# Cross attention with key tiles in pairs, and sums one pair behind across batches

**Trace summary.** The page is one execution under the profiler, slowest core; times in us unless marked ns, Lnnn a source line. Parts: engine busy times, 40 slices in busy tenths (PEclk is TensorE's granted clock), DMA queues, the critical chain, the costliest instruction groups (busy, mean ns, idle before and its releaser), DMA issues.

```text
span 1022.8 us, 22662 instructions
## 1 busy us (share of the span) xinstructions
PE 884.3 (86%) x9792; PEld 528.3 (52%) x9792; DVE 621.7 (61%) x1163; ACT 506.9 (50%) x710; POOL 435.5 (43%) x280
## 2 busy tenths in 40 slices
PE   3677688697799999997888999999879799999996
PEld 1444453453266666664434666666445156666663
DVE  5766637637777777723547676675254766776632
ACT  1244423250255555555432667766445247666662
POOL 4525224465458888540614344344024143444100
PEclk9867778999699999999996999999999879999998
DMA  5555442100113332240111222125010102232200
GB/s 171 216 171 153 132 168 101 27 20 19 27 32 81 88 88 53 60 182 17 30 32 43 78 77 77 47 58 191 32 46 1 45 32 77 79 95 65 54 2 10
DMA packets 33163, 76.12 MB, mean 74 GB/s; under 512 B 5576, under 2 KB 17960, under 8 KB 32424
## 3 DMA queue, kind: packets, MB, share of 16 engines
q1 hardware_dynamic: 31912, 68.53, 23.7%
q0 software_dynamic: 1152, 6.14, 1.6%
HBM read 40.64 MB, written 6.37 MB: 46 GB/s over the span
## 4 chain that ended last, share of the span: by engine, by line
PE 59%; DVE 25%; ACT 8%; DMA 3%; issue 3%; DVEq 0%; SPq 0%
PE ps L747 11%; DVE partmax L1344 11%; PE ps L758 8%; PE ps L715 6%; PE ps L429 4%; DMA val<-in_ctxN 3%; PE ps L431 3%; PE ps L430 3%; ACT probT L1044 2%; DVE kl L1331 2%; PE ps L762 2%; PE ps L552 2%; ACT qdst L1037 1%; PE ps L855 1%; PE ps L601 1%
## 5 line engine op out<-in xcount | busy, mean ns | idle before, releaser
L1344 DVE TENSOR_REDUCE partmax<-ps 128x1 f32<-128x500 f32 x504 | 307.6, 670 | 78.2 <-PE ps L715 74.1
L1044 ACT ACTIVATE probT<-ps 125x896 f32<-125x896 f32 x288 | 264.1, 917 | 157.3 <-PE ps L747 155.2
L747 PE MATMUL ps<-qdst,kst 97*125 97x224 f16 x1152 | 173.2, 273 | 2.3 <-issue 2.3
L758 PE MATMUL ps<-probT,val 125*32 125x168 f32 x2304 | 146.2, 319 | 4.4 <-ACT probT L1044 4.4
L715 PE MATMUL ps<-kh,qdh 64*128 64x500 f16 (+1 forms) x504 | 134.8, 407 | 11.1 <-DVE partmax L1344 7.9
L747 PEld LDWEIGHTS ps<-qdst,kst 97*125 97x125 f16 x1152 | 112.2, 137 | 24.6 <-issue 3.7
L1547 POOL TENSOR_TENSOR qdh<-mask,qh 128x896 f16<-128x896 f16 x24 | 45.1, 1880 | 176.6 <-PE ps L715 136.6
L762 PE MATMUL ps<-probT,val 125*32 125x56 f32 x2304 | 85.1, 213 | 0.0
L758 PEld LDWEIGHTS ps<-probT,val 125*32 125x32 f32 x2304 | 48.9, 108 | 68.7 <-issue 47.7
L762 PEld LDWEIGHTS ps<-probT,val 125*32 125x32 f32 x2304 | 78.1, 110 | 7.5
L1573 POOL TENSOR_TENSOR qsl<-mask,ql 128x896 f16<-128x896 f16 x24 | 45.9, 1911 | 78.8 <-ACT probT L995 78.6
(11 more groups left out here) (271 smaller groups left out, 1449.2 us busy)
## 6 DMA issues: line engine op xcount, KB each, us to landing
ctx<-in_ctxT SPq DMA_DIRECT2D x24, 750.0 KB, 5.7
kst<-kh SPq DMA_DIRECT2D x192, 93.8 KB, 2.2
kst<-kl SPq DMA_DIRECT2D x96, 93.8 KB, 2.2
val<-in_ctxN SPq DMA_DIRECT2D x8, 750.0 KB
normed_context<-ropek POOLq DMA_DIRECT2D x8, 750.0 KB, 4.5
ctx<-normed_context SPq DMA_DIRECT2D x8, 750.0 KB, 4.2
wb<-in_w SPq DMA_DIRECT2D x1, 2053.5 KB, 15.7
wa<-in_w SPq DMA_DIRECT2D x1, 1932.0 KB, 11.3
```

Of the source, the lines that this page charges most:

```text
L747: last = mm(ps[0:KP, 2 * (kt % 2) + j // 2, (j % 2) * GQ:(j % 2 + 1) * GQ], kst[e][:, j, kt * KP:(kt + 1) * KP], qdst[e][:, j, :, :].rearr ...
L758: mm(ps[32 * t:32 * t + 32, 4, 0:3 * NQ], val[e][:, kt, 3 * VC * t:3 * VC * t + 32], probT[:, kt % PTS, 3 * NQ * t:3 * NQ * (t + 1)], star ...
L1044: A(probT[:, kt % PTS, :].rearrange("p (s c) -> p s c", s=2), ps[0:KP, 2 * (kt % 2):2 * (kt % 2) + 2, 0:2 * GQ], ACT.Exp, scale=SCALE).the ...
L1344: nc.vector.tensor_reduce(partmax[:, u * CH + chunk:u * CH + chunk + 1], ps[:, 8 - RING + r % RING, 0:NC], AX.X, ALU.max).then_inc(m_read, 1)
```

**Timings so far.**

| what | value |
|---|---|
| median of 3 runs | 1030.37 us (1030.03 to 1038.86) |
| the profiled execution | 1024.67 us, span 1022.8 us |
| busy, share of the span | PE 86%, DVE 61%, ACT 50%, POOL 43% |
| chain that ended last | PE 59%, DVE 25%, ACT 8%, DMA 3%, issue 3% |
| mean granted TensorE clock | 0.924 of full speed |
| one batch of cross attention, layer 1 | 23.71 us (GpSimd's write of qdst at 330.57 us to the next at 354.27 us) |
| one batch of cross attention, layer 3 | 22.46 us (the same write at 893.13 us and at 915.59 us) |

**Reference program.**

```python
k = context @ k_w.T              # 8 x 1500 x 128; layer 1: _rope(k), layers 2 and 3: + bias
v = context @ v_w.T
scores = jnp.einsum('bqhd,bkhd->bhqk', q, k) * scale
w = jax.nn.softmax(scores, axis=-1)
out = jnp.einsum('bhqk,bkhd->bqhd', w, v)
x = x + out.reshape(B, L, 128) @ ca_out_w.T
```

**Modification.**

- TensorE issues two score tiles in a row, then a part of the side work, then the two sum tiles of the pair before, then more side work. The sums of a batch's last pair are issued within the first pair of the next batch; only the last batch of a layer finishes its own.
- ScalarE takes both exponentials of a pair before the evacuations of V and K of that pair. An evacuation of V waits until the sums that read the old values are done.
- The side work is laid out anew: the keys come at slots 6, 8 and 11 (layers 2 and 3), or 6 to 11 (layer 1). In layers 2 and 3 VectorE instead of ScalarE copies the turned maxima. VectorE keeps the low half of the keys.
- The masked high queries go to two buffers (`qsh`) in place of one, so that GpSimd no longer waits for the maxima to finish with it; GpSimd splits the context ahead of spreading the queries, and casts it with a copy in place of a multiply by one.
- VectorE copies a batch's sums after the first slot of the next batch.

```diff
@@ -76,7 +76,8 @@
-UNITS = [[0, 4, 1, 5, 3, 2, 6], [0, 4, 3, 1, 5, 2, 6], [3, 0, 4, 1, 5, 2, 6]]
+MAXIMA = [(0, 0), (0, 4), (0, 1), (0, 5), (0, 3), (0, 2), (0, 6), (1, 0), (1, 4), (1, 3), (1, 1), (1, 5), (1, 2), (1, 6), (2, 3),
+          (2, 0), (2, 4), (2, 1), (2, 5), (2, 2), (2, 6)]
@@ -106,9 +107,8 @@
 def side_work(rotary):
-    keys = [["K", "R"]] * 3 if rotary else [["K"]] * 3
-    slots = [list(s) for s in ("MMV", "MMM", "MMV", "MMM", "MMV", "MMM", "MM", "MM", "MM")]
-    slots += [list(keys[0]), ["T", "T"], keys[1] + keys[2]]
+    tail = ("MMK", "MMR", "MMK", "R", "TTK", "R") if rotary else ("MMK", "MM", "MMK", "", "TT", "K")
+    slots = [list(s) for s in ("MMV", "MMM", "MMV", "MMM", "MMV", "MMM") + tail]
     seen, at, ring = {}, 0, []
@@ -191,7 +191,6 @@
         mask3 = sb("mask3", [96, HG, NQ], F16)
-        qdh = sb("qdh", [P, NH, NQ], F16)
         qdst = [sb(f"qdst{e}", [PK, NST, HG, NQ], F16) for e in range(2)]
@@ -659,18 +658,15 @@
+            def k_gone(layer, n, i):
+
+                pe.wait_ge(kl_ready, n.count(CH, i + 1))
+
             def wait_ring(layer, g, r, held):
                 if held is None:
-                    if r >= RING:
-                        return
-                    kind, i = SIDE[layer][1][r]
-                    n = g.plus(1)
-                    if kind == "T":
-                        return
-                else:
-                    kind, i = held
-                    n = g.plus(2)
+                    held, g = SIDE[layer][1][r], g.plus(-1)
+                kind, i = held
                 if kind == "M":
@@ -678,9 +674,9 @@
                 elif layer == 1:
-                    pe.wait_ge(k_read, n.count(2 * CH, 2 * i + (2 if kind == "R" else 1)))
+                    pe.wait_ge(k_read, g.plus(2).count(2 * CH, 2 * i + (2 if kind == "R" else 1)))
                 else:
-                    pe.wait_ge(kl_ready, n.count(CH, i + 1))
+                    k_gone(layer, g.plus(2), i)
@@ -705,13 +701,13 @@
-                chunk, u = i // U, UNITS[i // U][i % U]
+                chunk, u = MAXIMA[i]
                 if i == 0:
                     pe.wait_ge(qdh_ready, n.count(1, 1))
-                if i % U == 0:
+                if i == 0 or MAXIMA[i - 1][0] < chunk:
                     pe.wait_ge(kh_ready, n.count(CH, chunk + 1))
                 dims = slice(0, P) if u == 3 else slice(0, P // 2) if u < 3 else slice(P // 2, P)
-                rows = qdh[:, :, :].rearrange("p h q -> p (h q)")[dims, u * P:(u + 1) * P]
+                rows = qsh[n.parity][:, :, :].rearrange("p h q -> p (h q)")[dims, u * P:(u + 1) * P]
                 mm(ps[:, ring(r), 0:NC], rows, kh[n.parity][dims, chunk * NC:(chunk + 1) * NC], start=True, stop=True).then_inc(m_sum, 1)
@@ -741,7 +737,7 @@
                     pe.wait_ge(kst_loaded[e], g.paired(16 * 3 * NST, 16 * 3 * NST))
-                if kt >= 2:
+                if g.count(KT, kt - 1) > 0:
                     pe.wait_ge(exp_done, g.count(KT, kt - 1))
@@ -763,29 +759,34 @@
+            def beside(layer, g, slot, kinds, earlier):
+
+                for kind, i, r, held in SIDE[layer][0][slot]:
+                    if kind in kinds:
+                        side_piece(layer, g, kind, i, r, held, kinds)
+                if earlier and 1 <= slot <= 2 * NBLK:
+                    if slot == 1:
+                        pe.wait_ge(o_copied, g.count(1, 1))
+                    k, name, at, signal = (slot - 1, "total", 5, o_total) if slot <= NBLK else (slot - 1 - NBLK, "own", 6, o_whole)
+                    last = mm(ps[:, at, 0:EARLY.stop], c(name)[:, k * P:(k + 1) * P], osums[:, k, EARLY], start=k == 0, stop=k == NBLK - 1)
+                    if k == NBLK - 1:
+                        last.then_inc(signal, 1)
+
             def cross_batch(layer, g, kinds, earlier=False):
-                for kt in range(KT):
-                    score_tile(layer, g, kt)
-                    if earlier and kt == 0:
-                        pe.wait_ge(o_copied, g.count(1, 1))
-                    if earlier and kt < NBLK:
-
-                        last = mm(ps[:, 5, 0:EARLY.stop], c("total")[:, kt * P:(kt + 1) * P], osums[:, kt, EARLY], start=kt == 0, stop=kt == NBLK - 1)
-                        if kt == NBLK - 1:
-                            last.then_inc(o_total, 1)
-                    elif earlier and kt < 2 * NBLK:
-                        k = kt - NBLK
-                        last = mm(ps[:, 6, 0:EARLY.stop], c("own")[:, k * P:(k + 1) * P], osums[:, k, EARLY], start=k == 0, stop=k == NBLK - 1)
-                        if k == NBLK - 1:
-                            last.then_inc(o_whole, 1)
-                    if kt == KT - 1:
-                        sum_tile(layer, g, kt - 1)
-                    for kind, i, r, held in SIDE[layer][0][kt]:
-                        if kind in kinds:
-                            side_piece(layer, g, kind, i, r, held, kinds)
-                    if 0 < kt < KT - 1:
-                        sum_tile(layer, g, kt - 1)
-                sum_tile(layer, g, KT - 1)
+                for pair in range(KT // 2):
+                    score_tile(layer, g, 2 * pair)
+                    score_tile(layer, g, 2 * pair + 1)
+                    beside(layer, g, 2 * pair, kinds, earlier)
+                    if pair:
+                        sum_tile(layer, g, 2 * pair - 2)
+                        sum_tile(layer, g, 2 * pair - 1)
+                    elif g.base % NB:
+                        sum_tile(layer, g.plus(-1), KT - 2)
+                        sum_tile(layer, g.plus(-1), KT - 1)
+                    beside(layer, g, 2 * pair + 1, kinds, earlier)
+                if earlier:
+                    sum_tile(layer, g, KT - 2)
+                    sum_tile(layer, g, KT - 1)
@@ -1019,13 +1020,18 @@
                     return
+                cols = slice(i * NC, (i + 1) * NC)
                 act.wait_ge(k_sum, n.count(CH, i + 1))
-                r = i if n.base % NB < 2 else [p[2] for s in SIDE[layer][0] for p in s if p[:2] == ("K", i)][0]
-                A(kh[n.parity][:, i * NC:(i + 1) * NC], ps[:, 8 - RING + r % RING, 0:NC], ACT.Identity, bias=w(layer, "ca_kb")).then_inc(kh_ready, 1)
+                bank = i
+                if n.base % NB >= 2:
+                    bank = [p[2] for s in SIDE[layer][0] for p in s if p[:2] == ("K", i)][0] % RING
+                A(kh[n.parity][:, cols], ps[:, 8 - RING + bank, 0:NC], ACT.Identity, bias=w(layer, "ca_kb")).then_inc(kh_ready, 1)
...
                 act.wait_ge(v_sum, n.count(CH, p + 1))
+                if n.base >= 2:
+                    act.wait_ge(av_sum, n.count(KT, -KT))
                 heads = val[n.parity][:, 4 * p:4 * p + 4, 0:NH * VC].rearrange("p t (h c) -> p t h c", c=VC)
@@ -1037,18 +1043,20 @@
             def cross_batch(layer, g, kinds):
-                for kt in range(KT):
-                    act.wait_ge(st_sum, g.count(KT, kt + 1))
-                    if kt >= PTS:
-                        act.wait_ge(av_sum, g.count(KT, kt + 1 - PTS))
-                    A(probT[:, kt % PTS, :].rearrange("p (s c) -> p s c", s=2), ps[0:KP, 2 * (kt % 2):2 * (kt % 2) + 2, 0:2 * GQ], ACT.Exp, scale=SCALE).then_inc(exp_done, 1)
-                    for kind, i, r, _ in SIDE[layer][0][kt]:
-                        if kind not in kinds:
-                            continue
+                for pair in range(KT // 2):
+                    evacuate = [piece for slot in SIDE[layer][0][2 * pair:2 * pair + 2] for piece in slot if piece[0] in kinds]
+                    for kt in (2 * pair, 2 * pair + 1):
+                        act.wait_ge(st_sum, g.count(KT, kt + 1))
+                        if g.count(KT, kt + 1 - PTS) > 0:
+                            act.wait_ge(av_sum, g.count(KT, kt + 1 - PTS))
+                        A(probT[:, kt % PTS, :].rearrange("p (s c) -> p s c", s=2), ps[0:KP, 2 * (kt % 2):2 * (kt % 2) + 2, 0:2 * GQ], ACT.Exp, scale=SCALE).then_inc(exp_done, 1)
+                        if layer == 1 and kt % 2 == 0:
+                            for kind, i, r, _ in evacuate:
+                                if kind == "T":
+                                    take_maxima(layer, g.plus(1), i, r)
+                    for kind, i, r, _ in evacuate:
                         if kind == "V":
                             take_values(layer, g.plus(1), i, r)
-                        elif kind == "T":
-                            take_maxima(layer, g.plus(1), i, r)
                         elif kind == "K":
@@ -1347,8 +1355,19 @@
+            def take_maxima(layer, n, half, r):
+
+                dve.wait_ge(t_sum, n.count(2, half + 1))
+                cols = slice(4 * half * P, min(HQ, 4 * half * P + 4 * P))
+                row = qdst[n.parity][96:97, :, :, :].rearrange("p j h q -> p (j h q)")
+                nc.vector.tensor_copy(row[:, cols], ps[96:97, 8 - RING + r % RING, 0:cols.stop - cols.start]).then_inc(t_read, 1)
+
+            def copy_sums_of(g):
```

(28 more changed lines are left out.)

**Forecast.** TensorE was taken to set the time in steady cross attention; 20 us from layers 2 and 3, 11 us from layer 1 and about 1 us for each of three last batches made 34 us saved: 996 us, range 976 to 1020.

**After the run.** The edit saved 0.61% of the run time.

The changed kernel takes 1026.93 us (median of 20 runs, 1023.58 to 1031.81), the kernel before 1032.28 us (median of 20): a ratio of 0.9939, with a 95% interval of 0.9915 to 0.9962. The changed kernel is faster by 0.6%, not by the 3.3% of the prediction.

What follows compares the result with a forecast made beforehand.

Steps and rivals of the forecast that it cites:

- The turns: TensorE in cross attention: four shape turns for two tiles instead of six, saving about 0.27 us a pair.
- What the pairs bring to a whole batch: Cross attention: 1.4 us kept a batch in layers 2 and 3, 1.6 us in layer 1.
- The wait for the last exponential: End of a cross attention batch: the last sums' wait for the last exponential, 0.41 us, goes too.
- The limit by maxima: First three pairs of a batch: five maxima, 3.35 us of VectorE each, become the limit with three banks.
- The rival of the prediction: Three key thirds: late high half delays VectorE and ring about 1.3 us each, 55 us, near 1050 us; slower chance 0.08.
- TensorE's busy time: Steady cross attention, layer 3: TensorE sets the time, 21.7 us busy in a batch of 22.4 us.

**Why the prediction was wrong: the new slots were charged with nothing.**

The prediction forecast 996 us, 34 us less, and 1026.93 us was measured, 5.4 us less by the medians (ratio 0.9939, 0.9915 to 0.9962).

**The main cause.** The change holds two opposite things. Taking tiles in pairs, with the rest of the change, is worth 3.3%; laying the projections of the keys into slots that still carry maxima gives 2.7 points of it back. With the table of side work alone put back to that of the kernel before, the changed kernel took 1000.97 us, a ratio of 0.9665 (0.9613 to 0.9717). With the new table alone in the kernel before, it took 1051.52 us, a ratio of 1.020 (1.0132 to 1.0267). In a batch of layer 1 the new table costs 1.9 us with pairs and 2.5 us without, in a batch of layer 3 0.85 and 0.54 us. The prediction took the new table for a mere move of work and had no term for it, which is to put it at nothing without a reason; that is the step that failed.

**How the new slots cost.** Four kinds of side work share a ring of three PSUM banks, in a fixed order: M, a block of scores whose row maximum VectorE takes; V, a projection of values; K and, in layer 1, its rotated twin R, projections of keys. A batch walks through twelve slots, one for each tile of keys. TensorE goes through its list in order, and so does VectorE, which reads each block of maxima in about 0.6 us (the profile gives 0.67 us for the duration of one, but starts in a row are 0.6 us apart). A key projection that comes while reductions are behind must wait for its bank, and holds up the sums and scores behind it. The loss sits where the keys were moved to: slots 0 to 5 take the same time with either table (to 0.02 us a pair), slots 6 to 11 take 12.72 us with the new and 10.80 us with the old in layer 1, and 9.76 and 8.90 us in layer 3. Over four batches of layer 1, TensorE's weight loads waited 13.3 us for VectorE in the ring with the new slots and 5.1 us with the old, and in layer 3 they waited 9.2 and 5.1 us for reductions. In layer 1 half of the loss has a second source: VectorE takes K and R in one step at K's place, but R is now made one slot later, so VectorE stands for it (1.10 us, then 0.89 us in the next such step) while finished blocks of maxima wait behind it. With R taken at R's own place a batch fell from 24.40 to 23.35 us. The Trainium skill, in TensorE: Matmul & The Clock Gate, section "Architectural detail: the array is 16× 32×32, not 1× 128×128", says that ScalarE and VectorE are strictly first in, first out; the trace agrees for VectorE, which stood those 1.10 us, part of them in front of ready work: with the maxima put ahead of R it stood 0.36 us there.

**The turns: right in kind, a little too low in size.** The prediction held that TensorE pays for each turn from one shape of matmul to another, and took 0.27 us saved a pair. Two score tiles in a row took 0.87 us (0.91 us in the last two pairs of a batch) against 1.06 us apart, two sum tiles 0.90 us against 1.04, so 0.29 to 0.33 us a pair. What the pairs bring to a whole batch, once the slots are set aside, was taken somewhat too high: 1.6 and 1.4 us were forecast, 1.22 us in layer 1 and 1.10 us in layer 3 were measured. For the kernel the forecast 34 us stand against 3.3% (2.8 to 3.9%) in time, or 27 us over the three cross attentions in the traces (632.1 to 604.8 us). That these are so near is in part luck, as the next two points show.

**The wait for the last exponential cost nothing.** The prediction counted as a further gain that the last sums of a batch wait 0.41 us for their exponential. In the kernel before this is idle time of the weight loads alone (layer 3):

```profile
913.14 0.92 ACT L1044 ACTIVATE probT<-ps 125x896 f32<-125x896 f32 x1
...
914.09 0.37 PE L431 MATMUL ps<-ctxh,kvl 128*128 128x500 f16 x1
914.39 0.16 PEld L758 LDWEIGHTS ps<-probT,val 125*32 125x32 f32 x8 [0.41 <-ACT probT L1044]
```

The exponential ends at 914.06 us, before TensorE starts its last K matmul (L431), and the sums (L758) start 0.30 us after that matmul. At 910.05 us the same 0.41 us stand behind another K, put down to issue. So the term was nothing.

**The limit by maxima: seen, but sized by busy time instead of by the loop.** The prediction put 3.35 us of VectorE's work against each of the first three pairs, which carry five blocks of maxima and a V. What binds there is a loop through both engines, to be read in the changed kernel's timeline of layer 3 (start us, us; L428 begins V, L754 the sums, L711 is M):

```profile
900.35 0.27 PE L428 MATMUL ps<-kvh,ctxh 128*125 128x128 f16 x1
...
901.18 0.49 PE L754 MATMUL ps<-probT,val 125*32 125x168 f32 x8
...
902.09 0.70 PE L711 MATMUL ps<-kh,qsh 64*128 64x500 f16 x3
902.51 3.02 DVE L1352 TENSOR_REDUCE partmax<-ps 128x1 f32<-128x500 f32 x5 [0.88 <-PE ps L711]
...
904.41 0.27 PE L428 MATMUL ps<-kvh,ctxh 128*125 128x128 f16 x1 [0.20 <-DVE partmax L1352]
```

V takes 0.83 us, two sum tiles 0.91 us, the first M is there for VectorE 0.42 us later, its three reductions take 1.81 us, and 0.09 us on the next V may start: 4.06 us, the length of the pair. The kernel before had a sum tile (L758) and a score tile (L747) in that place, 1.05 us in place of 0.91:

```profile
897.50 0.27 PE L429 MATMUL ps<-kvh,ctxh 128*125 128x128 f16 x1 [0.20 <-DVE partmax L1344]
...
898.33 0.49 PE L758 MATMUL ps<-probT,val 125*32 125x168 f32 x8
...
899.38 0.70 PE L715 MATMUL ps<-kh,qdh 64*128 64x500 f16 x3
...
901.71 0.27 PE L429 MATMUL ps<-kvh,ctxh 128*125 128x128 f16 x1 [0.20 <-DVE partmax L1344]
```

There the loop took 4.21 us. So of the 0.33 us saved on TensorE only 0.15 us left the loop, though neither engine is full in it: VectorE stands 0.88 us. The first three pairs of this batch took 12.30 us together before and 12.44 us after; what the pairs gain is gained in the three thinner ones, 10.16 us before, 9.76 us after and 8.90 us with the old slots. With the reductions cut to 125 of the 500 columns such a pair took 3.46 us, the changed kernel 976.45 us and the kernel before 997.97 us: the whole change, new slots and all, is then worth 2.2%, against 0.6%.

**The start of a batch.** The prediction had no cost there, and two waits came. The first pair of a batch in layer 3 took 4.83 us, against 3.93 us before. The second M waits 0.46 us for the low half of the last keys, and the bank of V comes free 0.46 us late, as ScalarE may write the values only after the late sums have read the old ones. With those sums issued ahead of the side work the first pair took 4.05 us, but the second 0.24 us more, and the kernel took 1022.3 us (0.9865, 0.9795 to 0.9934), not clear of the changed kernel.

**The rival of the prediction came only at one place.** It feared that VectorE would wait longer for ScalarE's high half of the keys and hold up the ring by about 1.3 us at each of three key thirds. In about 90 us of layer 3 these waits fell from 18.7 us (9 of them) to 7.5 us (12). But the one at the end of a batch is what the second M waits for: VectorE stood 1.21 us for that high half, and TensorE 0.46 us for VectorE, where it was 0.26 us before. That is 0.2 us more a batch.

**What TensorE's busy time said.** The prediction began with 21.7 us of busy TensorE in a batch of 22.4 us. With the same matmuls in pairs and the old slots it was 20.27 us of 21.36. So that busy time held turns, 0.3 us a pair. The Trainium skill, in Perfetto Trace Analysis, section "Identifying the Most-Contended Engine", holds the matmul busy share for no good measure of how near the limit a kernel is; these two batches agree.

**What stays open.** The copy of the maxima by VectorE, the second buffer for the queries and GpSimd's new order were not tried alone, so the 3.3% belong to the pairs together with these. Each kernel has one trace; the periods within it repeat to 0.1 us, but how the gain splits over layers rests on these alone. The cost of the keys' early place that the order of K and R does not explain, 0.85 us a batch, was traced to the waits for banks but not split between the slots.

**What to carry to other kernels.**

When a change packs one engine's work tighter and moves other work at the same time, price the move by itself: look for which buffer each moved piece takes, who must have emptied it by then, and whether that engine is behind at that point. Where two in-order engines share a small ring, add up the loop (produce, other work in between, consume) instead of comparing busy times; the saving counts only as far as it lies in that loop. And an engine that takes two inputs in one step must be given them together, or it stands in front of work that is ready.

**What the runs showed of the hardware beside that.**

GpSimd casts 128 x 1500 fp32 numbers to fp16 in 1437 ns with a copy, and took 2728 ns for the same with a multiply by one that is broadcast. From its start to the next instruction it is 1.51 us against 2.77 us. It saves 1.3 us of GpSimd a batch; whether it saves any time was not tried alone, but GpSimd was busy for 18.9 us of a batch of 24.4 us.

The same matmuls outside the batches of cross attention took different times in the two profiled executions. Without the three cross attentions 390.7 us of the span are left before and 395.6 us after. Busy time in layer 3 from its start to its first cross tiles, before:

```profile
745.30:823.80 78.50, 62.99 (x454) 29.06 (x455) 46.53 (x76) 29.87 (x49) 22.78 (x19) 0.90 0.13 30
```

and after:

```profile
743.20:827.80 84.60, 69.01 (x454) 31.43 (x455) 46.66 (x76) 29.87 (x49) 30.84 (x23) 0.82 0.15 37
```

The matmuls are the same 454, as are VectorE's 76 and ScalarE's 49 instructions; the mean granted clock is 0.90 and 0.82 (a mix of the levels of 2.4 and 1.2 GHz), and the stretch is 6.1 us longer. Of this, 3.2 us lie ahead of the cross attention, where GpSimd's 16 instructions are the same too (52.0 us at a clock of 0.97, 55.2 us at 0.91). The other 2.9 us lie at its head (26.5 us at 0.78, 29.4 us at 0.65), where GpSimd does four instructions more after the change, so there the clock need not be all. The 4.9 us outside the cross attentions hide the 3.9 us gained inside them when only the two spans are compared. In the batches shown above the granted clock was 1.00 in both.
